# Pipelined loops of a decoder: four units per pass instead of two, with a hint for the return branch

### Which function is being tuned?

```python
x = x + _L0_attn_ref(_layernorm(x, axis=-1), Wq, Wk, Wv, Wo, bo)
x = x + _L0_xattn_ref(_layernorm(x, axis=-1), ctx_1024, ctx_1024, Wq, Wk, Wv, Wo)
x = x + _L0_ffn_ref(_layernorm(x, axis=-1), ...)
# _L0_ffn_ref:
for i in range(6):
    x = attn_layer(shift_tokens(x), Wqkv[i], q_scale[i], k_scale[i], Wo[i]) + x
    x = ffn_layer(shift_tokens(x), ln_g[i], ln_b[i], W1[i], b1[i], W2[i], b2[i]) + x
```

### What was edited?

A pass of the loop holds four turns where the number of full turns divides by four (self, cross and local: 7 passes of 4 turns), and two as before in the feed-forward stage (3 passes of 2). In all of these loops, the feed-forward one too, `hint_back_edge=True` puts a branch hint as the engine's first instruction of each pass, which announces the compare-and-branch at the end of the pass and its target. The outer loop over the layers is as it was.

```diff
             hold(eng)
-            with eng.Fori(0, (units - lags) // 2) as j:
-                for p in range(2):
-                    turn(Turn(base, j * 2 + (lags + p), p, last=lags))
+            body = 4 if (units - lags) % 4 == 0 else 2
+            with nc.Fori(0, (units - lags) // body, engines=[eng.engine], hint_back_edge=True) as j:
+                for k in range(body):
+                    turn(Turn(base, j * body + (lags + k), k % 2, last=lags))
             for v in range(units, units + lags):
                 turn(Turn(base, v, v % 2, first=v - units + 1, last=lags))
```

### Where does the old version spend its time?

One profiled execution on the slowest core, in us unless ns is written; L12 is line 12 of the kernel. 1 busy time (PEld: TensorE's weight loads), 2 busy tenths in 40 slices (PEclk: granted clock), 3 DMA queues, 4 the chain that ended last, 5 costly groups with the idle time before them and its releaser, 6 DMA issues.

```text
span 4402.3 us, 147218 instructions
## 1 busy us (share of the span) xinstructions
PE 4009.9 (91%) x51200; PEld 3192.1 (73%) x51200; DVE 3457.7 (79%) x5529; ACT 2855.8 (65%) x7503; POOL 2695.6 (61%) x3429
## 2 busy tenths in 40 slices
PE   6999799996999889998899988999889998899997
PEld 5888688874777667776677766777667776677775
DVE  7999444447999579995699966999659997599984
ACT  5887577765777457774477754777547775377762
POOL 3333322227888368884588844888548886388871
PEclk9999899998999899999999989999899999899998
DMA  2000000000111101111011110111101111011110
GB/s 67 0 0 0 7 0 0 0 17 20 34 34 33 37 17 34 34 34 42 16 34 33 33 45 11 34 33 33 49 7 34 33 33 41 19 30 33 33 38 20
DMA packets 76825, 115.91 MB, mean 26 GB/s; under 512 B 22049, under 2 KB 30754, under 8 KB 75810
## 3 DMA queue, kind: packets, MB, share of 16 engines
q1 hardware_dynamic: 76706, 114.12, 10.4%
HBM read 23.86 MB, written 2.10 MB: 6 GB/s over the span
## 4 chain that ended last, share of the span: by engine, by line
PE 44%; POOL 17%; issue 16%; DVE 14%; ACT 5%; SPq 1%; POOLq 1%; DMA 1%; DVEq 0%; ACTq 0%
PE bank L1413 7%; POOL rsb L498 5%; PE bank L1370 4%; POOL P L505 4%; PE bank L1157 4%; PE bank L1159 3%; PE bank L1226 3%; PE bank L1158 3%; DVE n2c L993 3%; DVE tu L979 3%; PE bank L1204 3%; PE bank L1480 3%; DVE rs L1014 2%; ACT sq_k L715 2%; PE bank L1238 2%
## 5 line engine op out<-in xcount | busy, mean ns | idle before, releaser
L467 POOL TENSOR_TENSOR rsb<-tu 128x512 f32<-128x512 f32 x768 | 981.4, 1289 | 253.7 <-PE bank L1370 207.3
L979 DVE TENSOR_TENSOR tu<-bank,tab 128x1024 f32<-128x1024 f32 x768 | 935.1, 1218 | 122.7 <-ACT sq_k L715 55.0
L430 POOL TENSOR_TENSOR P<-P,ri 128x512 f32<-128x512 f32 x256 | 266.1, 1039 | 590.2 <-DVE ri L886 590.2
L498 POOL TENSOR_TENSOR rsb<-rsb,rn 128x512 f32<-128x512 f32 x576 | 594.2, 1046 | 0.5
L1157 PE MATMUL bank<-W_high,yTh 128*128 128x512 f32 x1152 | 547.4, 475 | 44.3 <-DVE yTl L969 25.9
L1370 PE MATMUL bank<-ident,rsb 128*128 128x128 f32 x3072 | 496.1, 284 | 60.4 <-POOL rsb L498 60.4
L752 ACT ACTIVATE P<-bank,nb,rn 128x64 f32<-128x64 f32 x1536 | 494.1, 411 | 21.9 <-issue 11.8
L1159 PE MATMUL bank<-W_high,yTl 128*128 128x512 f32 x1152 | 462.7, 402 | 0.0
L1158 PE MATMUL bank<-W_low,yTh 128*128 128x512 f32 x1152 | 456.7, 396 | 0.0
L1370 PEld LDWEIGHTS bank<-ident,rsb 128*128 128x128 f32 x3072 | 336.5, 142 | 148.2 <-issue 111.3
L1389 PEld LDWEIGHTS bank<-KT,QP 64*32 64x32 f32 x24576 | 359.5, 107 | 87.6 <-issue 87.6
(11 more groups left out here) (138 smaller groups left out, 9094.3 us busy)
## 6 DMA issues: line engine op xcount, KB each, us to landing
QP<-PTs SPq DMA_DIRECT2D x672, 64.0 KB, 2.0
V<-PTs SPq DMA_DIRECT2D x672, 64.0 KB, 2.0
W<-attn_w_dram SPq DMA_DIRECT2D x6, 2048.0 KB, 7.8
WF<-ffn_w_dram SPq DMA_DIRECT2D x6, 644.0 KB, 4.2
XA<-x_dram SPq DMA_DIRECT2D x4, 512.0 KB, 5.9
W<-cross_w_dram SPq DMA_DIRECT2D x1, 2048.0 KB, 9.6
out_dram<-XA SPq DMA_DIRECT2D x1, 2048.0 KB, 8.7
scl<-qk_scale_dram SPq DMA_DIRECT2D x1, 384.0 KB, 5.0
```

What stands on the lines that cost most here:

```text
L467: pool.tensor_tensor(r, t[:, 0], t[:, 1, :, ::-1, :], ALU.add).then_inc(C.rsum.sem, 1)
L498: pool.tensor_tensor(r, r, rn[:, k:k + 8].unsqueeze(2).to_broadcast([T, 8, DH]), ALU.mult).then_inc(C.normed.sem, 1)
L979: dve.tensor_tensor(t, ps, tb, ALU.mult).then_inc(C.rotated.sem, 1)
```

### What were the times without the change?

| what | value |
|---|---|
| time, median of 3 runs | 4394.18 us (4391.62 to 4397.37) |
| profiled execution: time, span | 4404.15 us, 4402.3 us |
| busy share of the span | PE 91%, PEld 73%, DVE 79%, ACT 65%, POOL 61% |
| chain that ended last, by engine | PE 44%, POOL 17%, issue 16%, DVE 14%, ACT 5% |
| granted TensorE clock, mean | 0.963 |

### Did it help?

Change in run time: +0.79%.

The changed kernel takes 4432.87 us (median of 4 runs, 4427.85 to 4436.06) beside 4395.77 us for the kernel before in the same comparison. The ratio is 1.0079, with a 95% interval of 1.0064 to 1.0093: slower by some 35 us (37 between the two medians). The profiled execution has a span of 4431.9 us, 29.6 us more than before.

The account below looks back on a forecast made before the run. The prediction took the chain through matmuls, GpSimd and VectorE work and waits between them, not branches, as the bound. Small savings on returns and 1 to 2 us in feed-forward summed to about -2 us: 4392 us, between 4377 and 4414.

Parts of the forecast that it names:

- A return costs at most about 0.01 us in the local stage: Self, cross and six local loops: 56 returns taken away, 0.6 us at 0.01 us each, 2.8 at 0.05 us.
- The hints add one short instruction to each of 74 passes: All hinted loops: one short instruction more per pass on 74 passes, mostly under other work; no time of its own given.
- The sum: Whole kernel: return savings, feed-forward gain and added hints together, about -2 us.
- Code loading hardly shows now: Whole run before: 99 packets with 1.62 MB, too few for loops that fetch their body again each pass.
- The strongest way to slower: Doubled loops: bodies no longer stay loaded, 56 passes wait 3.80 us each, 213 us, 4607 us; slower at all had 0.21.
- 1 to 2 us won in the feed-forward loops: Feed-forward loops, still two turns: the hint saves 1 to 2 us of 0.50 us on 12 returns, 6.0 in all.
- The range of 4377 to 4414 us: Whole kernel, around 4392 us: chances 0.21 faster by over 0.2%, 0.58 within 0.2%, 0.21 slower.

### Why was the prediction wrong?

The main cause: the change leaves the steady turns as they were (13.70 us a local turn in both traces) and adds waits for code between the loops. At the return of the loop over the layers ScalarE waits 1.9 to 2.1 us, five times; where TensorE leaves its hinted four-turn loops of the self and local stages it waits up to 2.8 us; VectorE waits 3.94 us once, behind the self stage. In each of these waits, or just ahead of it, a code packet starts, and the engine goes on 1.6 to 3.2 us after that start. With TensorE alone changed the kernel is slower by 0.27%, with the other engines alone by 0.40%; the full change costs 0.79%.

1. **"A return costs at most about 0.01 us in the local stage, so taking away 56 of them is worth 0.6 us": right for what it says, and the wrong place to look.** The turns stay 13.70 us apart. But only the steady part had been read; nothing had been asked about leaving a loop or returning to the next layer, and there the difference arose: of 29.6 us between the two traces, 13.0 us lie in the six drains of the local stage (the last four units of a layer), 11.5 us at the five layer boundaries, and 5.6 us ahead of the first local unit.

2. **"The hints add one short instruction to each of 74 passes, mostly under other work": the step that failed.** The sum put the added instructions at nothing, because it took them as time to execute only, and had no term for the code that they move. As code they cost ScalarE a load at each layer. With four semaphore increments that nothing waits for added to the kernel before, one at the head of each pass on ScalarE, it was slower by 0.25% (4410.06 against 4398.19 us), with 2.25 to 2.46 us of idle time at each of the five layer heads, where there was none, and 26 code packets in the last five layers, where there were none either. That is about a third of what the whole change costs, without any hint and without any longer body. Announcing the return of the loop over the layers as well did not remove the wait.

3. **"Code loading hardly shows now": true of the kernel before, and no ground for what comes after.** The page counts the packets that load code, so 99 in q8 and 20 in q14 before say only that the loops as they were hold up nothing; they do not say how little is missing until one no longer stays loaded. The changed kernel loads 121 and 51.

4. **The strongest way to slower, doubled bodies that no longer stay loaded, was a real one, and the hint is what held it off.** With four turns and no hint the kernel took 4533.89 us, 3.1% more than before: at each of 36 returns of the local loops TensorE's loads stood idle 1.75 to 2.82 us, and 445 packets were loaded instead of 99. The forecast put 3.80 us on 56 passes; it was 3.6 us on 36. That the two prices are close is luck: the 3.80 us had been read from a weight load in the filling turns that waited for VectorE's data (3.57 us, by its matmul's row), and no code packet starts in it. With the hint these returns are free again, and the price comes at the exits: the first step behind a local loop starts 2.2 to 4.4 us after the start of VectorE's last addition, where it was 1.5 us, and only when TensorE has both the four turns and the hint. The packets show why: in the second layer, for one, none starts for 342 us of the hinted loop, and the one with which the wait goes starts as the loop ends. In the kernel before none is needed there.

5. **"1 to 2 us won in the feed-forward loops": none.** The turn across a return takes 9.55 us with the hint and took 9.56 without.

6. **The range of 4377 to 4414 us** allowed for a loss of 0.45% at most. It had no term for code that an outer loop or a loop's exit has to load.

The Trainium skill, "Runtime: NRT & Kernel Launch", section "Instruction fetch mechanics", says that TensorE holds 128 KiB of code, refilled in blocks of 16 KiB, and that a taken branch waits for a fetch when its target is not in a window of two such blocks. The runs agree on TensorE's blocks: a packet of q8 carries 16.4 KB (7.29 MB in 445). They also agree that a branch can wait for code: without the hint 9 packets start in each four-turn local pass. They differ on the window: the pass that loads 9 packets without the hint runs over and over with it, and loads none, so TensorE keeps more than two blocks. For the other engines the page gives the same 16 KiB, while q14, whose count follows their code, carries 8.2 KB a packet (0.42 MB in 51); the measurement decides.

What stays open: why announcing the outer return does not bring ScalarE's code forward; why with the hint the long local body stays loaded; and why VectorE's 3.94 us behind the self stage come only with four turns and the hint on that engine (3.83 us where TensorE was left alone, none with either half of the change).

### What carries over to other kernels?

When a change lengthens code or moves it, read the trace where loops are left and where outer loops return, not only the steady pass, and compare the packets of the instruction queues on the two pages and the times at which they start: here a steady pass unchanged to 0.01 us went with a kernel slower by 0.79%. In this kernel the hint paid only where the body is loaded again without it (129 us in the local loops with four turns); with two turns there was nothing to save, and the kernel was 0.37% slower. As many idle instructions on ScalarE alone cost 0.25%. A change of four instructions can therefore look like an effect of the idea it carries; the same number of idle instructions, put in the same places, tells the two apart.

### What did the runs show of the hardware that was not expected?

Four instructions that wait for nothing brought five waits of 2.25 to 2.46 us: ScalarE's loop over the layers had run without loading code from the first feed-forward stage on, and then loaded some in each layer. With the hint, a four-turn body that is otherwise loaded on every pass stays loaded, and the code behind the loop is loaded only when the loop ends. And the queue tells the engine: q8 counts 99, 121 or 445 as TensorE's loops are changed and nothing else, and q14 goes from 20 to between 46 and 81 with the other engines' code (22 with TensorE alone changed).
